# Joining the mixture stage and the cross attention in one block, with the last six mixture blocks run by halves

**Trace summary.** One profiled execution on the slowest core, in us unless ns is written; L12 is line 12 of the kernel. 1 busy time (PEld: TensorE's weight loads), 2 busy tenths in 40 slices (PEclk: granted clock), 3 DMA queues, 4 the chain that ended last, 5 costly groups with the idle time before them and its releaser, 6 DMA issues. The chain is left out here.

```text
span 489.0 us, 9330 instructions; the slowest of 8 cores (486.3 to 489.0 us)
## 1 busy us (share of the span) xinstructions
PE 463.0 (95%) x3511; PEld 432.9 (89%) x3511; DVE 334.2 (68%) x751; ACT 286.6 (59%) x580; POOL 146.2 (30%) x254
## 2 busy tenths in 40 slices
PE   7999899999999999999999999999999987997876
PEld 6597799999999999999998999999999976775765
DVE  2844867679677767778789634445755578777796
ACT  1644554554654555555654676756668747774673
POOL 1513104351212202001065346755874203000010
PEclk9899999999999999999999999999999999999997
DMA  6610041003010100000027135588554100000001
GB/s 185 207 43 2 1 141 34 1 0 141 1 32 2 34 2 1 11 1 11 1 93 224 39 106 171 173 245 246 182 189 139 32 1 1 3 1 1 1 1 43
DMA packets 13843, 33.54 MB, mean 69 GB/s; under 512 B 1869, under 2 KB 5415, under 8 KB 12263
## 3 DMA queue, kind: packets, MB, share of 16 engines
q1 hardware_dynamic: 13383, 32.56, 21.6%
q10 hardware_dynamic: 416, 0.39, 0.4%
HBM read 32.28 MB, written 0.66 MB: 67 GB/s over the span
## 5 line engine op out<-in xcount | busy, mean ns | idle before, releaser
L571 POOL COPY x_p<-x_p 128x26 f32<-128x26 f32 x64 | 11.1, 206 | 164.0 <-ACT x_p L664 164.0
L788 DVE TENSOR_TENSOR x_ptl<-x_ps,x_pth 128x512 fp32r<-128x512 f32 (+1 forms) x96 | 50.3, 551 | 10.2 <-ACT x_pth L639 9.7
L639 ACT ACTIVATE x_pth<-x_ps 128x512 fp32r<-128x512 f32 (+1 forms) x96 | 46.9, 526 | 17.6 <-PE x_ps L966 17.2
L828 DVE TENSOR_SCALAR_CACHE_REDUCE x_p<-x_ps 128x1182 f32<-128x1182 f32 x32 | 44.4, 1387 | 3.9 <-PE x_ps L978 2.5
L966 PE MATMUL x_ps<-all_ident,x_p 128*128 128x128 f32 x320 | 45.8, 274 | 0.1
L1512 DVE TENSOR_TENSOR moe_gl<-moe_ps,moe_gh 128x514 fp32r<-128x514 f32 x36 | 25.0, 694 | 30.5 <-ACT moe_gh L1391 30.5
L664 ACT ACTIVATE x_p<-x_p,x_nmx 128x1178 f32<-128x1178 f32 x32 | 40.9, 1277 | 4.6 <-DVE x_p L828 4.1
L1007 PE MATMUL x_ps<-x_pth,x_vh 128*128 128x256 f32 (+1 forms) x144 | 42.7, 296 | 0.3
L1603 PE MATMUL moe_ps<-moe_xh,moe_wh 128*128 128x258 f32 x144 | 41.1, 286 | 0.2 <-DVE moe_gl L1425 0.2
L1614 PE MATMUL moe_ps<-moe_gh,moe_wl 128*128 128x256 f32 (+1 forms) x144 | 40.8, 284 | 0.0
L1614 PE MATMUL moe_ps<-moe_gl,moe_wh 128*128 128x256 f32 (+1 forms) x144 | 40.7, 283 | 0.0
(11 more groups left out here) (451 smaller groups left out, 1491.6 us busy)
## 6 DMA issues: line engine op xcount, KB each, us to landing
moe_gate<-moe_cw_rows SPq DMA_DIRECT2D x64, 128.5 KB, 6.0
all_wraw<-in_wmoe SPq DMA_DIRECT2D x5, 1024.0 KB, 6.4
moe_raw<-in_wmoe SPq DMA_DIRECT2D x5, 1024.0 KB, 6.4
x_early<-in_wf SPq DMA_DIRECT2D x4, 512.0 KB, 9.7
x_raw_kq<-in_wkq SPq DMA_DIRECT2D x7, 256.0 KB, 3.4
x_early<-in_xc SPq DMA_DIRECT2D x1, 1562.0 KB, 10.4
all_wraw<-in_wq SPq DMA_DIRECT2D x1, 1024.0 KB, 9.3
x_raw_v<-in_wv SPq DMA_DIRECT2D x4, 256.0 KB, 7.3
```

The lines of the kernel that those rows point to most:

```text
L639: act.activation(turn_dst(pth, x, lo, hi), turn_src(x, g), ACT.Copy).then_inc(hi_done, 1)
L788: last = dve.tensor_tensor(turn_dst(ptl, x, lo, mid), turn_src(x, g)[:, 0:mid - lo, :], turn_dst(pth, x, lo, mid).bitcast(F32), ALU.subtract)
L828: dve.tensor_scalar(p[:, w % NP, 0:3 * SN].rearrange("p (b c) -> p b c", c=SN), scores, -R_SCALE, R_BIG, ALU.mult, ALU.min, accum_out=nmx[ ...
```

**Old kernel.**

- time, median of 3 runs: 491.73 us (491.23 to 508.95)
- the profiled execution: 490.83 us; span of its slowest core (core 1) 489.0 us
- spans of the 8 cores: 486.3 to 489.0 us, granted clock 0.989 to 0.996
- busy, share of the span: PE 95%, DVE 68%, ACT 59%, POOL 30%

**Reference program.**

```python
x = x + jnp.tanh(g_xattn[0]) * _L0_xattn_ref(ctx_1024, _layernorm(x, axis=-1), ...)
x = x + jnp.tanh(g_ffn[0]) * _L0_ffn_ref(_layernorm(x, axis=-1), ...)
x = x + jnp.tanh(g_xattn[1]) * _L1_xattn_ref(_layernorm(x, axis=-1), ctx_1024, ...)
x = x + jnp.tanh(g_ffn[1]) * _L1_ffn_ref(_layernorm(x, axis=-1), ...)
...
def _L0_ffn_ref(x, router_w, router_b, w1, b1, w2, b2, sw1, sb1, sw2, sb2):
    xf = x.reshape(-1, d_)
    probs = jax.nn.softmax(xf @ router_w + router_b, axis=-1)
    tw, ti = jax.lax.top_k(probs, K)              # K = 8 of 64 experts, hidden 64 each
    tw = tw / jnp.sum(tw, axis=-1, keepdims=True)
    def body(acc, p):
        W1, B1, W2, B2, e = p
        h = jax.nn.silu(xf @ W1 + B1) @ W2 + B2
        cw = jnp.sum(jnp.where(ti == e, tw, 0.0), axis=-1)
        return (acc + cw[:, None] * h, None)
    routed, _ = jax.lax.scan(body, jnp.zeros_like(xf), (w1, b1, w2, b2, jnp.arange(w1.shape[0])))
    ...
    return (routed + shared).reshape(b_, s_, d_)
...
def _L1_xattn_ref(x, context, Wq, Wk, Wv, Wo, bo):      # 16 heads of 16, 154 context tokens
    q = x @ Wq.T
    k = context @ Wk.T
    v = context @ Wv.T
    ...
    scores = jnp.where(causal[None, None, :, :], scores, -jnp.inf)
    probs = jax.nn.softmax(scores, axis=-1)
    y = jnp.einsum('bhqk,bhkd->bhqd', probs, v)
    return y @ Wo.T + bo
```

**Patch.**

- The cross attention joins the mixture's block of programs; its own block is gone.
- The last six mixture blocks are run as 12 half steps: the first 256 columns of all six, then the other 258 of all six.
- Within the second half's steps, the first two tiles are turned back, added, measured, normalised and turned; their root is made by GpSimd's power in place of ScalarE's square root. The next tiles are turned back after the last step, and added and measured in step 0 of the attention, behind its first maximum.
- The three tiles' normalisation moves from VectorE to GpSimd (step 1), and so do the attention's output bias and the halo's query masks; the second half of the queries moves from step 0 to step 2, the halo's own attention from steps 1 to 5 to steps 3 to 6.
- The spins of 22 and 8 transposes before the attention become one of 6, and the 4 spins before its first scores are left out.
- In the steady blocks the feed-forward weights' four loads come in four blocks instead of eight and their eight sums two to a block; the gate buffer has six slots instead of four.

```diff
-        NRAW, NW, NG, LAG, AHEAD = 2, 6, 4, 2, 3
+        NRAW, NW, NG, LAG, AHEAD = 2, 6, 6, 2, 3
...
+        EARLY, MADE, TAIL = 4, 8, 6
+        LATE = BLOCKS - TAIL
...
-        FSCALE = FSUM + F.SUMS
+        FSCALE = FSUM + F.SUMS // 2
...
+        def late(n):
+
+            return LATE + n % TAIL, n // TAIL
...
+        def y_turn(pe, t):
+            pe.wait_ge(y_kept[0], KT if t < FIRST else KT + 1)
+            if t >= FIRST:
+                pe.wait_ge(y_kept[1], 1)
+            cols = slice(t * P, (t + 1) * P) if t < TILES else slice(OWN, NT)
+            for d in range(KT):
+                last = pe.transpose(y_bank(t)[:, d * P:(d + 1) * P], yT[:, d, cols], ident[:, :])
+            last.then_inc(y_turned, 1)
+
+        def y_add(dve, t):
+            r = slice(0, P) if t < TILES else slice(0, 1)
+            dve.wait_ge(y_turned, t + 2 - t % 2 if t < TILES else ALL)
+            dve.scalar_tensor_tensor(xres[r, t, :], y_bank(t)[r, :], tg[r, :], xres[r, t, :], ALU.mult, ALU.add).then_inc(y_added, 1)
...
-                if at >= 0 and at % 2 == 0 and at // 2 < F.PIECES:
-                    F.load(sp, A, at // 2)
+                if 0 <= at < F.PIECES:
+                    F.load(sp, A, at)
...
+            pool.wait_ge(stats, 3)
+            power_root(pool, S, slice(0, FIRST)).then_inc(rooted, 1)
...
-            act.wait_ge(half_done, 1)
             act.wait_ge(sb2_made, 1)
-            for d in range(KT):
-                act.activation(yT[:, d, out_cols(0)], out_bank(d, 0), ACT.Identity, bias=sb2[:, d:d + 1]).then_inc(y_kept[0], 1)
-            act.wait_ge(*block_out(BLOCKS - 1))
-            act.activation(yT[:, 0, out_cols(1)], out_bank(0, 1), ACT.Identity, bias=sb2[:, 0:1]).then_inc(y_kept[0], 1)
-            act.activation(s5[:, 0:1], S.rstd[:, 0:1], ACT.Sqrt)
-            act.wait_ge(stats, 3)
-            act.activation(S.root[:, 0:FIRST], S.var[:, 0:FIRST], ACT.Sqrt).then_inc(rooted, 1)
+            for n in range(2 * TAIL):
+                u = late(n)[0]
+                act.wait_ge(e_hid, late_count(n))
+                act.activation(late_hidden(n), late_hidden(n), ACT.Silu, bias=S.col("b1")[:, u - R:u - R + 1]).then_inc(e_silu, 1)
+                if n < AHEAD:
+                    high(u + AHEAD)
+                if n == TAIL + 1:
+                    act.wait_ge(e_out, late_count(TAIL - 1))
+                    for d in range(KT):
+                        act.activation(yT[:, d, out_cols(0)], out_bank(d, 0), ACT.Identity, bias=sb2[:, d:d + 1]).then_inc(y_kept[0], 1)
+                act.wait_ge(gate_done, LATE - R + n + 1)
+                if n < 4:
+                    act.wait_ge(*block_out(LATE - 2 + n % 2))
+                else:
+                    act.wait_ge(e_out, late_count(n - 4))
+                act.activation(late_g(gh, n), late_hidden(n), ACT.Copy).then_inc(e_high, 1)
+                if n == AHEAD:
+                    F.act_finish(act, F.PIECES - 1)
             act.wait_ge(n_turned, 1)
             act.activation(X.xTh[:, :, token_part(0)], n_bank, ACT.Copy).then_inc(n_hi, 1)
+            act.wait_ge(e_out, late_count(2 * TAIL - 1))
+            act.activation(yT[:, 0, out_cols(1)], out_bank(0, 1), ACT.Identity, bias=sb2[:, 0:1]).then_inc(y_kept[0], 1)
...
-                    F.dve_sum(dve, u - FSUM)
+                    F.dve_sum(dve, 2 * (u - FSUM))
+                    F.dve_sum(dve, 2 * (u - FSUM) + 1)
...
+            def late_gate(n):
+                q = late(n)[0] - R
+                dve.wait_ge(e_silu, late_count(n))
+                dve.wait_ge(gate_in[q % NG], 32 * (q // NG + 1))
+                dve.tensor_tensor(late_hidden(n), late_hidden(n), gate[:, q % NG, out_cols(n // TAIL)], ALU.mult).then_inc(gate_done, 1)
+
+            def late_low(n):
+                dve.wait_ge(e_high, late_count(n))
+                dve.tensor_tensor(late_g(gl, n), late_hidden(n), late_g(gh, n).bitcast(F32), ALU.subtract).then_inc(e_split, 1)
+
+            for n in range(TAIL + 1):
+                late_gate(n)
+                late_low(n)
+            n = TAIL + 1
+            late_gate(n)
+            late_low(n)
+            for t in range(FIRST):
+                y_add(dve, t)
+            late_gate(n + 1)
+            dve.wait_ge(y_added, FIRST)
+            for t in range(FIRST):
+                own.step(dve.bn_stats(S.st[:, t, :], S.xres[:, t, :]))
+            late_low(n + 1)
+            own.wait()
+            for t in range(FIRST):
+                own.step(dve.bn_aggr(S.mv[:, t, :], S.st[:, t, :]))
+            late_gate(n + 2)
+            own.wait()
+            dve.tensor_scalar(S.var[:, 0:FIRST], S.mv[:, 0:FIRST, 1], EPS, None, ALU.add).then_inc(stats, 1)
+            late_low(n + 2)
+            late_gate(n + 3)
+            dve.wait_ge(stats, 3)
+            dve.wait_ge(rooted, 3)
+            newton_polish(own, dve, S.var[:, 0:FIRST], S.root[:, 0:FIRST], S.rstd[:, 0:FIRST])
+            late_low(n + 3)
+            late_gate(n + 4)
+            for t in range(FIRST):
+                dve.tensor_scalar(z_out[:, t, :], xres[:, t, :], S.mv[:, t, 0:1], S.rstd[:, t:t + 1], ALU.subtract, ALU.mult).then_inc(n_ready, 1)
+            late_low(n + 4)
+            dve.wait_ge(n_hi, 1)
+            dve.tensor_tensor(X.xTl[:, :, token_part(0)], n_bank, X.xTh[:, :, token_part(0)].bitcast(F32), ALU.subtract).then_inc(n_lo, 1)
+            dve.wait_ge(e_out, late_count(2 * TAIL - 1))
             dve.tensor_scalar(yT[:, 1, out_cols(1)], out_bank(1, 1), sb2[:, 1:2], None, ALU.add).then_inc(y_kept[1], 1)
-            for t in range(ALL):
-                dve.wait_ge(y_turned, t + 1)
-                r = slice(0, P) if t < TILES else slice(0, 1)
-                bank = t if t < TILES else ROUTE
-                dve.scalar_tensor_tensor(xres[r, t, :], ps[r, bank, 0:DIM], tg[r, :], xres[r, t, :], ALU.mult, ALU.add).then_inc(y_added, 1)
-                if t == FIRST - 1:
-                    dve.wait_ge(y_added, FIRST)
-                    moments(own, dve, S, range(FIRST))
-                    own.wait()
-                    dve.tensor_scalar(S.var[:, 0:FIRST], S.mv[:, 0:FIRST, 1], EPS, None, ALU.add).then_inc(stats, 1)
-                if t == FIRST:
-                    dve.wait_ge(stats, 3)
-                    dve.wait_ge(rooted, 3)
-                    newton_rsqrt(own, dve, S.var[:, 0:FIRST], S.root[:, 0:FIRST], S.rstd[:, 0:FIRST])
-                    for i in range(FIRST):
-                        dve.tensor_scalar(z[:, i, :], xres[:, i, :], S.mv[:, i, 0:1], S.rstd[:, i:i + 1], ALU.subtract, ALU.mult).then_inc(n_ready, 1)
-            dve.wait_ge(y_added, ALL)
-            dve.wait_ge(n_hi, 1)
-            own.link(dve.tensor_tensor(X.xTl[:, :, token_part(0)], n_bank, X.xTh[:, :, token_part(0)].bitcast(F32), ALU.subtract))
...
-            for u in range(EARLY, BLOCKS + LAG):
+            for u in range(EARLY, LATE + LAG):
                 if u == EARLY + 1:
                     pe.wait_ge(shifted, 1)
                     spin(pe, ps[:, ROUTE, :], ident, 12)
-                if u < BLOCKS:
+                if u < LATE:
                     hidden(u)
+                else:
+                    late_hide(u - LATE)
...
-            for t in range(TILES):
-                pe.wait_ge(y_kept[0], KT if t < FIRST else KT + 1)
-                if t >= FIRST:
-                    pe.wait_ge(y_kept[1], 1)
-                for d in range(KT):
-                    last = pe.transpose(ps[:, t, d * P:(d + 1) * P], yT[:, d, t * P:(t + 1) * P], ident[:, :])
-                last.then_inc(y_turned, 1)
-            for d in range(KT):
-                last = pe.transpose(ps[0:2, ROUTE, d * P:(d + 1) * P], yT[:, d, OWN:NT], ident[:, :])
-            last.then_inc(y_turned, 1)
-            spin(pe, ps[:, OUT + 1, :], ident, 22)
+            for n in range(LAG, TAIL + LAG):
+                late_hide(n)
+                late_project(n - LAG)
+            n = TAIL + LAG
+            late_hide(n)
+            for t in range(FIRST):
+                y_turn(pe, t)
+            late_project(n - 2)
+            late_hide(n + 1)
+            late_hide(n + 2)
+            late_project(n - 1)
+            late_hide(n + 3)
+            late_project(n)
+            late_project(n + 1)
+            late_project(n + 2)
             for t in range(FIRST):
                 pe.wait_ge(n_ready, t + 1)
                 for k in range(KT):
-                    last = pe.transpose(n_bank[:, k, t * P:(t + 1) * P], z[:, t, k * P:(k + 1) * P], ident[:, :])
+                    last = pe.transpose(n_bank[:, k, t * P:(t + 1) * P], z_out[:, t, k * P:(k + 1) * P], ident[:, :])
             last.then_inc(n_turned, 1)
-            spin(pe, ps[:, OUT + 1, :], ident, 8)
+            late_project(n + 3)
+            spin(pe, ps[:, LATE_LG, :], ident, 6)
...
-        block = ctx.enter_context(nc.Block())
...
+        X_AT, Q_AT = 1, 2
+        H_AT = (3, 4, 4, 5, 5, 6)
...
```

(177 more changed lines are left out.)

59 lines of the change are left out of this document (28 added, 31 removed).

**After the run.** The edit hardly moved the run time (+0.26%).

The changed kernel took 492.97 us (median of 20 runs), the kernel before 491.86 us in the runs beside it: ratio 1.0026, 95% interval 1.0014 to 1.0039. Some executions of both kernels were several per cent slower, with a lower clock on one die or both; the ratio leaves them out and gives 1.3 us, where the two medians differ by 1.1. So the change made the kernel slower, by 1.3 us, where 488.0 was forecast. The profiled execution took 492.68 us, the span of its slowest core (core 6) 490.7 us. Busy shares hardly moved: PE 95%, DVE 68%, ACT 58%, POOL 31%.

What follows compares the result with a forecast made beforehand. TensorE is full until the mixture ends; the 9.7 us gap before the first score, not an engine's throughput, is what the change acts on. Gain 6.2 - 2 - 0.5 = 3.7 us, so 488.0 us, range 483 to 492.5.

Steps and rivals of the forecast that it cites:

- The gap: Between the mixture's end and the attention's first score: of 9.7 us, 3.5 us stay, a gain of 6.2 us.
- The second half's price: Mixture's second half steps: VectorE's added work, some 3.3 us in four steps, stalls TensorE by about 2 us.
- The attention: Attention's first step: moved adds and moments roughly paid for by work sent to GpSimd; net 0, at most 0.5 us lost.
- The strongest way to the other side: VectorE's waits stall the second half beyond the gap's gain; packed feed-forward loads delay weights and gates 3 us: 495 us.

**Why the prediction was wrong.**

The forecast was a gain of 3.7 us, from 6.2 us of gap saved, 2 us of stall in the second half and at most 0.5 us lost in the attention. The result is a loss of 1.3 us.

- **The gap: right.** Forecast: of some 9.7 us between the start of the mixture's last matmul and the first score, 3.5 stay and 6.2 are won. Measured, 9.69 us became 3.18: 6.51 us won. What stays is what was named, with the exponential's table load (1.28 us on ScalarE at 396.84) and the first query product and its split in it.
- **The second half's price: the size right in part by luck, half wrong in kind.** Forecast: about 2 us of TensorE stall within the mixture blocks that run by halves, as VectorE has some 0.6 us free in each half step. Measured: from the Silu of block 24, a mark that both kernels share, the mixture ends 2.03 us later. Of it 0.3 us come ahead of the halves (from block 24 to block 34 TensorE takes 29.2 us in place of 28.9) and 1.7 us in them. Some 0.9 us are no stall but eight transposes of 0.11 us (four that turn the sums, four the normalised tiles), which used to lie in the gap and stood at nothing in this term. The other 0.8 us in the halves are small gaps between matmuls, and that VectorE causes them is not shown: the largest, 0.4 us, comes before the sums are turned, where TensorE waits for ScalarE. VectorE took its half operations at 0.42 to 0.43 us each, as forecast.
- **The attention: this step failed.** Forecast: the residual adds and the layer norm's moments of the last three tiles, moved into the first step, are paid for by what moves to GpSimd, net 0, at most 0.5 us lost. Measured: 5.2 us lost between the first score and the feed-forward. Step 0 became 2.35 us shorter, steps 1 and 2 by 4.10 and 3.20 us longer.
  - *The clock, 1.6 us.* The change drops most of the spins (transposes that nobody reads) at the attention's entry, 34 down to 6, and moves long waits into its first steps. The forecast counted the spins as "no work" and put no price on leaving them out. On seven of eight cores TensorE's granted clock then fell to 0.50, 1.2 GHz. With spins put into these waits and nothing else changed it stayed at 1.00 on all cores up to 420 us, steps 1 and 2 took 1.65 us less and the kernel 491.0 us, level with the one before (ratio 0.9998). Whether the dropped spins, in their old place, would have held it was not run.
  - *GpSimd, about 1 us.* The normalisations that went to GpSimd were taken as gone from the path. But TensorE turns these tiles in its fixed order ahead of the next scores, and GpSimd needs 1220 ns for a normalisation that takes VectorE 413 ns, so that three of them take 3.63 us in place of 1.06. With spins in the waits and the clock at 1.00 both times, moving them to VectorE shortened step 1 from 6.27 to 5.27 us and the way to the feed-forward by 0.8 us.
  - *The adds and moments, 1.4 us.* In the kernel before they lay ahead of the first score, within the 9.4 us of gap. In step 0 they stand between two maxima on VectorE. Left out, with the normalisations on VectorE, they let the feed-forward start 1.4 us earlier; the kernel took 488.55 us in place of 489.62, a difference that the intervals do not part.
  - *The rest, some 1.2 us* (5.2 less the three), is not isolated. Step 2 still takes 6.73 us against 4.01 in the kernel before; it now holds the second query half, with two products through one bank and a round trip over ScalarE and VectorE for each. Moving the second of them behind step 3's first scores made the kernel slower by 2.5 us: step 2 became shorter, step 3 longer by more. So the cause of this part stays open.
- **The strongest way to the other side: not what happened.** The packed feed-forward loads were to delay the steady blocks by up to 3 us. From the Silu of block 4 to that of block 24 both kernels take 63.3 to 63.4 us, and from there to block 34 TensorE takes 0.3 us longer, so the packing cost 0.4 us at most.

The main cause of the measured outcome is thus the work that the change put into the attention's first steps on a path that TensorE follows in order, above all the three normalisations on GpSimd together with the clock that fell beside them. Putting them back on VectorE, with nothing else changed, took the kernel from 492.97 to 489.62 us (ratio to the kernel before 1.0026 and 0.9959), close to the 488.0 forecast. Of these 3.3 us some 1 is the wait for GpSimd. The clock accounts for another 1.6: with this edit it stayed up on seven of eight cores, though no spin was added. In the changed kernel five of the seven falls began within 0.3 us of the end of the third normalisation on GpSimd; the other two began ahead of the normalisations, and what decides those is open (below). What is left of the 3.3 lies in the feed-forward, which took 28.4 us with this edit and 29.1 in the changed kernel; between 465 and 480 us the clock fell on two cores with this edit and on six without it.

**What to carry to other kernels.**

Work that leaves a full engine for an idle one is off the path only if nobody that runs in order waits for it: look at what the consumer does next, and at what one such operation takes on the new engine. A gap that is closed at a stage's entry also had work and spins in it. That work now stands in the stage's own path, and the waits that open there may need spins of their own to hold the clock, so price both before the gap is booked as won. Measure both kernels from one mark that they share, stretch by stretch: a term that is right and one that is wrong show up there at once, and not in the total.

**What the runs showed of the hardware.**

- GpSimd took 1219 to 1224 ns for a subtract and multiply of 128x256 fp32 with two scalars per partition, VectorE 410 to 414 ns: 2.95 times as long. The Trainium skill, "GPSIMD Engine Reference", section 4.1 (Engine selection), calls one-input elementwise work there roughly line-rate and two-input work about 2 times slower. This operation has one tensor input, and the measurement decides.
- TensorE's clock can differ at the same load. On core 6, from 400 to 405 us, the changed kernel had TensorE busy for 2.92 us (21 matmuls) and the one with the normalisations on VectorE for 2.94 us (21 matmuls); the clock fell at 404.6 us in the first, ahead of GpSimd's normalisations, which start at 407.1 us, and stayed at 1.00 in the second. On core 5 of the changed kernel it fell ahead of them too, at 403.5 us. On five other cores it fell at 408.9 to 410.0 us, from 0.3 us before to 0.2 us after the end of the third normalisation. Core 4 kept 1.00 with 3.00 and 3.47 us busy of 5. With spins (4.09 and 4.50 us busy on core 6) it stayed up on all eight cores up to 420 us. So the fall comes at the low load of the first steps, which GpSimd's waits prolong, but no run here shows what decides it on one core. The Trainium skill, "TensorE: Matmul & The Clock Gate", Part 1, says that the array runs at 1.2 GHz after idling and at 2.4 GHz after sustained work; the traces agree in the direction.
- The half clock hides in the busy share: from 405 to 410 us on core 6, TensorE was 4.31 of 5 us busy with 19 matmuls at a granted clock of 0.50 in the changed kernel, and 4.30 us busy with 32 at 1.00 in the one with the normalisations on VectorE.
